# Token-major linear keys by DVE block transposes instead of TensorE transposes, quadratic keys written in place by ACT

## The edit

DVE takes the linear keys straight from PSUM, where the heads product left them: four block transposes for each unit, each of 32 partitions by four blocks of 32 tokens, write `lk` token-major. The four TensorE transposes, the DVE copy behind them and the tile `kl` are gone. ACT writes the quadratic keys to partitions 32 to 63 of `kb` itself, as it did for unit 0 alone, and the transfer from `kl` to `kb` is gone. On DVE, `linear_keys(u + 1)` now stands between the gate of unit u and the mix of unit u+1; for unit 0 it stands ahead of `mix(0)`, and `stats(2)` has moved from there to behind `low_part(1)`. `keys_by_values(u)` also waits until ACT has read all heads, since it writes to the same bank.

```diff
-        p_lk = p_kv = p_heads = ps[:, 2, :]
+        p_kv = p_heads = ps[:, 2, :]
...
             def linear_keys(u):
-                dve.wait_ge(lk_done, u + 1)
+
+                dve.wait_ge(heads_done, u + 1)
                 if u:
                     dve.wait_ge(kv_done, u)
-                dve.tensor_copy(lk[:].rearrange("p t d -> p (t d)"), p_lk[:, 0:NT * QK]
-                                ).then_inc(lk_ready, 1)
+                by_token = p_heads[3 * QK:P, :].rearrange("p (t q j) -> p q t j", q=P // BLOCK, j=BLOCK)
+                for q4 in range(P // BLOCK):
+                    dve.transpose(lk[q4 * BLOCK:(q4 + 1) * BLOCK, :, :], by_token[:, q4, :, :]
+                                  ).then_inc(lk_ready, 1)
...
             transposed_mixed()
-            stats(2)
+            linear_keys(0)
             mix(0)
 
             for u in range(units):
                 if u == 0:
-                    linear_keys(0)
                     low_part(1)
+                    stats(2)
                     variances(2)
...
                     out_norm(u - 1)
-                    linear_keys(u)
                     if u + 1 < units:
...
                     gate(u)
                     if u + 2 < units:
                         flip_ratios(u + 2)
+                    linear_keys(u + 1)
                     mix(u + 1)
                     feed_forward(u)
...
-            def first_heads():
-                act.wait_ge(heads_done, 1)
-                act.activation(kb[QK:2 * QK, :], p_heads[2 * QK:3 * QK, :], ACT.Identity).then_inc(k_copied, 16)
-                act.activation(qb[0:2 * QK, :], p_heads[0:2 * QK, :], ACT.Identity).then_inc(heads_ready, 1)
-                act.activation(kl[2 * QK:P, :], p_heads[2 * QK:P, :], ACT.Identity).then_inc(heads_ready, 1)
-                act.activation(lqs[0:QK, :], p_heads[0:QK, :], ACT.Identity).then_inc(heads_ready, 1)
-
             def move_heads(n):
                 act.wait_ge(heads_done, n + 1)
-                act.wait_ge(lk_done, n)
-                act.wait_ge(k_copied, 16 * n)
-                act.activation(kl[2 * QK:P, :], p_heads[2 * QK:P, :], ACT.Identity).then_inc(heads_ready, 1)
-                act.wait_ge(lq_ready, n)
-                act.wait_ge(scores_done, n)
+                if n:
+                    act.wait_ge(scores_done, n)
+                    act.wait_ge(lq_ready, n)
+                act.activation(kb[QK:2 * QK, :], p_heads[2 * QK:3 * QK, :], ACT.Identity).then_inc(heads_ready, 1)
                 act.activation(qb[0:2 * QK, :], p_heads[0:2 * QK, :], ACT.Identity).then_inc(heads_ready, 1)
-                act.wait_ge(heads_ready, 3 * n + 1)
-                act.dma_start(kb[QK:2 * QK, :], kl[2 * QK:3 * QK, :]).then_inc(k_copied, 16)
-                act.wait_ge(att_done, EC * n)
+                if n:
+                    act.wait_ge(att_done, EC * n)
                 act.activation(lqs[0:QK, :], p_heads[0:QK, :], ACT.Identity).then_inc(heads_ready, 1)
...
             def scores(u):
...
-                    pe.wait_ge(heads_ready, 1)
-                else:
-                    pe.wait_ge(heads_ready, 3 * u + 2)
-                pe.wait_ge(k_copied, 16 * (u + 1))
+                pe.wait_ge(heads_ready, 3 * u + 2)
...
-            def linear_keys(u):
-                pe.wait_ge(heads_ready, 3 * (u + 1))
-                for t in range(NT):
-                    last = pe.transpose(p_lk[:, t * QK:(t + 1) * QK], kl[3 * QK:P, tile(t)],
-                                        cst[3 * QK:P, C_ID + 3 * QK:C_ID + P])
-                last.then_inc(lk_done, 1)
-
...
             def keys_by_values(u):
                 pe.wait_ge(v_ready, 2 * (u + 1))
-                pe.wait_ge(lk_ready, u + 1)
+                pe.wait_ge(heads_ready, 3 * (u + 1))
+                pe.wait_ge(lk_ready, P // BLOCK * (u + 1))
...
             for u in range(units):
                 scores(u)
-                linear_keys(u)
                 if u + 1 < units:
                     transposes(u + 1)
```

More of the change, by code:

```diff
@@ L118, in block_kernel @@
         kb = sb("kb", [P, UNIT])
-        kl = sb("kl", [P, UNIT])
         lk = sb("lk", [P, NT, QK])
@@ L165, in block_kernel @@
         q_loaded = [sem(f"q_loaded{p}") for p in range(2)]
-        k_copied, lq_copied = sem("k_copied"), sem("lq_copied")
+        lq_copied = sem("lq_copied")
         y_stored = [sem(f"y_stored{p}") for p in range(2)]
@@ L183, in block_kernel @@
         qk_done, s_ready, Z_ready = sem("qk_done"), sem("s_ready"), sem("Z_ready")
-        heads_done, lk_done = sem("heads_done"), sem("lk_done")
+        heads_done = sem("heads_done")
         heads_ready, lk_ready = sem("heads_ready"), sem("lk_ready")
@@ L824, in _ @@
             silu_gate(0)
-            first_heads()
+            move_heads(0)
             for u in range(units):
```

## The computation

```python
xn = _layernorm(x)
# attention, on a = layer norm of xn with weights
qk = silu(a @ Wqk.T + bqk);  v = silu(a @ Wv.T + bv)
quad_q, lin_q, quad_k, lin_k = rope(qk * gamma[i] + beta[i])      # four heads, 32 wide
attn = relu(quad_q @ quad_k.T / 64 + bias) ** 2                   # per group of 64
quad_out = attn @ v
lin_kv = einsum('bgnd,bgne->bde', lin_k, v) / n                   # per sequence of 256
out = silu(a @ Wg.T + bg) * (quad_out + lin_q @ lin_kv)
attention = layernorm(out @ Wo.T + bo)
# feed-forward, on xn and xn shifted by one token
ffn = sigmoid(xr @ W_r) * (square(relu(xk @ W_k)) @ W_v)
return x + attention + ffn
```

## Where the time went without the edit

| what | before |
|---|---|
| time, median of 3 runs | 128.41 us (128.25 to 128.83) |
| profiled execution, its own time | 129.74 us |
| its span | 127.1 us |
| PE busy | 119.8 us, 94% of the span, 963 matmuls |
| PE weight loads busy | 94.7 us |
| DVE busy | 90.7 us, 71% |
| ACT busy | 94.5 us, 74% |
| POOL busy | 83.4 us, 66% |
| chain that ended last | PE 82%, ACT 10%, issue 4%, DVE 2% |

### One profiled run, no edit

The page is one execution under the profiler, slowest core; times in us unless marked ns, Lnnn a source line. Parts: engine busy times, 40 slices in busy tenths (PEclk is TensorE's granted clock), DMA queues, the critical chain, the costliest instruction groups (busy, mean ns, idle before and its releaser), DMA issues.

```text
span 127.1 us, 3007 instructions
## 1 busy us (share of the span) xinstructions
PE 119.8 (94%) x963; PEld 94.7 (75%) x963; DVE 90.7 (71%) x301; ACT 94.5 (74%) x194; POOL 83.4 (66%) x101
## 2 busy tenths in 40 slices
PE   6979999999999999999999999999999999999950
PEld 2445777788689978797679868997779767986940
DVE  0677997799757974887667875797485666478573
ACT  1638798996889788877889598978887783877240
POOL 5456349964995499476976499449948736665061
PEclk9999999999999999999999999999999999999996
DMA  4964320024021602033202502030204011100202
GB/s 113 286 128 160 95 103 8 0 71 139 5 85 30 166 11 88 14 95 101 60 27 53 154 8 83 21 103 0 83 10 104 19 41 41 46 0 0 85 0 85
DMA packets 12545, 8.64 MB, mean 68 GB/s; under 512 B 2193, under 2 KB 10898, under 8 KB 12530
## 3 DMA queue, kind: packets, MB, share of 16 engines
q1 hardware_dynamic: 10672, 6.80, 18.3%
q10 hardware_dynamic: 1858, 1.66, 5.2%
HBM read 5.36 MB, written 2.11 MB: 59 GB/s over the span
## 4 chain that ended last, share of the span: by engine, by line
PE 82%; ACT 10%; issue 4%; DVE 2%; ACTq 0%; POOL 0%; DVEq 0%; POOLq 0%
PE ps L1005 11%; PE ps L1035 9%; PE ps L997 6%; PE ps L977 6%; PE ps L987 6%; PE ps L934 5%; PE ps L871 4%; PE ps L902 4%; PE ps L909 4%; PE ps L1024 4%; PE ps L906 3%; PE ps L962 3%; PE ps L907 3%; PE ps L944 3%; PE ps L1014 3%
## 5 line engine op out<-in xcount | busy, mean ns | idle before, releaser
L344 POOL TENSOR_TENSOR lqs<-qb,lqs 32x512 fp32r<-32x512 f32 x8 | 10.3, 1293 | 13.4 <-ACT lqs L711 10.5
L1005 PEld LDWEIGHTS ps<-a,v 128*128 128x128 f32 x128 | 14.9, 191 | 3.3 <-issue 3.3
L1005 PE MATMUL ps<-a,v 128*128 128x128 f32 x128 | 16.4, 281 | 0.0
L1035 PE MATMUL ps<-wo,gated 128*128 128x128 f32 x128 | 15.7, 276 | 0.1
L1035 PEld LDWEIGHTS ps<-wo,gated 128*128 128x128 f32 x128 | 14.9, 192 | 0.3 <-issue 0.3
L374 POOL TENSOR_TENSOR rstd<-var,mhalf 128x4 f32<-128x4 f32 x7 | 7.1, 1018 | 10.6 <-DVE var L548 10.6
L527 DVE TENSOR_TENSOR gated<-ps,g 128x512 f32<-128x512 f32 x14 | 9.0, 686 | 7.1 <-PE ps L1014 7.1
L367 POOL TENSOR_TENSOR rest<-ffn,xb 128x512 f32<-128x512 f32 x8 | 10.2, 1280 | 5.4 <-DVE ffn L535 4.8
L906 PE MATMUL ps<-xhi,whi 128*128 128x512 f32 x24 | 12.9, 538 | 0.7 <-issue 0.7
L741 ACT ACTIVATE v<-ps 128x512 f32<-128x512 f32 x16 | 9.4, 594 | 5.1 <-PE ps L946 4.4
L296 POOL TENSOR_TENSOR rstd<-var,mhalf 128x8 f32<-128x8 f32 x7 | 11.6, 1655 | 1.8 <-DVE var L442 1.5
(11 more groups left out here) (108 smaller groups left out, 314.7 us busy)
## 6 DMA issues: line engine op xcount, KB each, us to landing
X<-in_x SPq DMA_DIRECT2D x7, 256.0 KB, 4.5
Q<-ratio_rows SPq DMA_DIRECT2D x7, 256.0 KB, 3.4
out_y<-Y SPq DMA_DIRECT2D x7, 256.0 KB, 2.2
lqs<-lqs ACTq DMA_DIRECT2D x8, 64.0 KB, 2.0
ratio_rows<-qT SPq DMA_DIRECT2D x28, 0.5 KB
kb<-kl ACTq DMA_DIRECT2D x7, 64.0 KB, 2.0
w<-in_weights SPq DMA_DIRECT2D x1, 320.0 KB, 9.8
w<-in_weights SPq DMA_DIRECT2D x1, 288.0 KB, 3.4
```

The source lines that it names most:

```text
L344: pool.tensor_tensor(lqs[QK:2 * QK, :], qb[0:QK, :], lqs[0:QK, :].bitcast(F32), ALU.subtract).then_inc(lq_ready, 1)
L1005: pe.matmul(p_att[:, c, tile(t)], v[:, t, c * P:(c + 1) * P], a2[:, t, :], start=(t == 0), stop=False, skip_group_check=True)
L1035: last = pe.matmul(bank[:, tile(t)], gated[:, c, tile(t)], wo[:, c, :], start=False, stop=(c == EC - 1), skip_group_check=True)
```

## Timing with the edit

The kernel now needs 4.4% more time.

With the change the kernel takes 134.42 us (134.07 to 136.37) against 128.62 us for the kernel before on the same chip: a ratio of 1.0445, 95% interval 1.0402 to 1.0487. It is slower by 5.8 us. The forecast was 126.1 us. Slow runs, at a lower mean granted clock (that of 136.37 us here, at 0.975 against 0.986 or 0.987 in the other three), are in the medians and ranges of this document but not in its ratios.

The account below looks back on a forecast made before the run. The prediction took TensorE to bound the kernel in units 1 to 7: removing 0.36 us of key transposes seven times saves 2.5 us, with DVE's added work absorbed by idle time, giving 126.1 us, range 125.3 to 127.6 us.

Parts of the forecast that it names:

- TensorE bounds the kernel, and its four key transposes are worth 0.36 us a unit: TensorE, units 1 to 7: its chain runs without a gap, and removing the key transposes takes 0.36 us from each.
- The transposes on DVE cost at most 1.1 us a unit: DVE: four block transposes at 0.28 us or a little less each replace one 0.28 us copy, 0.85 us more.
- DVE's 1.4 us of idle time in a unit: DVE, ahead of feed-forward product (0.68 us) and low part (0.76 us): the added work fits, some 0.6 us to spare.
- The strongest way to the other side: DVE: block transposes of 0.57 us lose 0.6 us a unit for 0.36 won, near 129.9 us; slower by over 0.5%: 0.09.
- Unit 0 gains nothing: Unit 0: statistics of unit 2 come later, POOL's power and rotary inputs start some 0.7 us later, cancelling any gain.
- Seven units that win 0.36 us each end at 126.1 us: Whole kernel: seven times 0.36 us, 2.5 us, is won as long as nothing else becomes the last to end.

## Looking back

### Why the prediction was wrong

The main cause: four block transposes of 1.4 us on DVE, put ahead of the two token-shift mixes, pushed the second mix (`xr`) into POOL's low queries. In seven of the eight units `xr` then took 1.76 us instead of 0.74, and that 1.02 us lay in a loop through DVE and POOL which became longer than TensorE's own work. A unit went from 13.81 to 14.65 us, and the kernel from 128.62 to 134.42 us. With two waits on POOL that only move its operations out of DVE's way, and all of the change kept, the unit took 13.67 us and the kernel 127.43 us, 1.3% less than the kernel before (ratio 0.9870, interval 0.9790 to 0.9951).

Step by step:

- **TensorE bounds the kernel, and its four key transposes are worth 0.36 us a unit.** Right. In a kernel that leaves the key transposes out behind unit 0, so that DVE did nothing in their place, a unit took 13.45 us instead of 13.81.
- **The transposes on DVE cost at most 1.1 us a unit.** Too low, the mechanism right: four took 1.38 us from first to last, 0.32 us each with 0.03 us between them, against 0.28 us for the DVE copy that served as the measure.
- **DVE's 1.4 us of idle time in a unit (0.68 us ahead of the feed-forward product, 0.76 us ahead of the low part) absorb this, with 0.6 us to spare, so TensorE doesn't wait.** This is the step that failed: TensorE, without a gap before, was idle for 0.67 us of a unit. It was wrong in two ways. First, only the length of the new work was counted, and not where it moves the work behind it. Before, `xr` on DVE ended 0.20 us ahead of POOL's low queries. The 1.38 us put ahead of the mixes made them meet, and the meeting cost 1.02 us, three quarters as much as the new work itself. Secondly, idle time on an engine was taken for time to spare. The 0.76 us ahead of the low part couldn't help: POOL waits for a DVE variance ahead of it, and the chain runs on from there through POOL's residual sum, its powers and the rotary input, and back to DVE by the ratio that it transposes. That loop took 14.65 us with the meeting; without it I estimate 14.65 - 1.02 = 13.63 us, just below the 13.81 us of before but above the 13.45 us that TensorE then needs. With the two waits on POOL the units took 13.59 and 13.75 us in turn, which fits the sum, though TensorE has 73% of the chain that ended last there, so the loop alone wasn't measured.
- **The strongest way to the other side was a transpose twice as slow as the copy.** The time did end on that side, by another way: the transposes were near their estimate, and what doubled was an instruction that the change doesn't touch.
- **Unit 0 gains nothing.** Near: POOL's power started 0.95 us later, counted from the first scores, instead of the 0.7 us forecast, and from the first scores to the second the changed kernel took 0.1 us more (14.77 against 14.64 us).
- **Seven units that win 0.36 us each end at 126.1 us; with a transpose twice as slow they end at 129.9 us.** The sums don't quite come out: from the 128.41 us measured before, 2.5 us less is 125.9 us, and seven times 0.24 us more is 130.1 us. These 0.2 us are small beside the miss of 8.3 us.

The trace of the kernel before held a sign of the meetings. In unit 0 the first mix, `xk`, took 1.99 us instead of the 0.71 us of unit 2. It ran beside POOL's square (`kact`) and the sum `xb` behind it, and ended 0.56 us after `xb`:

```profile
23.39 1.03 POOL L360 TENSOR_TENSOR kact<-kr 128x512 f32<-128x512 f32 x1
24.23 1.99 DVE L497 SCALAR_TENSOR_TENSOR xk<-step,vec,xnT 128x512 f32<-128x512 f32 x1
24.38 1.28 POOL L353 TENSOR_TENSOR xb<-X,row 128x512 f32<-128x512 f32 x1
```

That the place alone does it was shown from the other end: with everything of the old way kept and only four such transposes added at that place, a unit took 14.64 us and `xr` 1.76 us. And the meeting moves on if it isn't taken out of the loop. With one wait alone, which moved only the low queries, POOL's residual sum met DVE's first variance operation instead, which went from 0.22 to 0.79 us, and the unit took 14.21 us, 13.67 plus most of that. With the mixes ahead of the transposes the first mix met POOL's square (1.38 us) and the unit took 14.15 us.

The Trainium skill has this, in "SBUF — State Buffer", section "Who interferes with whom": a DVE instruction with two SBUF inputs contends with a GpSimd instruction that reads SBUF, and what they contend for is an exclusive lock. The traces agree: both mixes read two SBUF tiles, `xr` ended 0.55 us after the low queries, and with the mixes in front `xk` ended 0.55 us after the square, so most of the 0.74 us that a mix takes alone came only after the POOL operation. By the same section of the Trainium skill a DVE instruction with at most one SBUF input, outside its two-port modes, doesn't contend. The traces agree for two groups: the transposes, which read PSUM, took 0.32 us each beside POOL's square and behind it, and the feed-forward product, with one of its inputs in PSUM, took 0.69 us beside the low queries in the kernel before and while POOL was idle in the changed one. Two things in the traces are less simple. One SBUF input alone was no safety: the variance operation that took 0.79 us beside the residual sum has only one. And not every POOL instruction that reads SBUF held one up: in the kernel before the output sums, with two SBUF inputs, took 1.13 us for four beside POOL's power of eight columns (1.65 us), and 1.59 us in the changed kernel, where they began beside the sum `xb`.

What stays open: of the 5.4 us by which the spans of the two profiles differ, 1.1 us lie ahead of the first scores, where TensorE, after 0.73 us of idle time, ran at the lower clock level for some 3 us. The kernel before had the same idle time there and kept the full clock. The kernel with four transposes added to the old way showed the lower level too, though its program up to there is that of the kernel before, and the changed kernel with the two waits on POOL, whose start is that of the changed kernel, didn't show it. So it isn't tied to the change by these runs, and how often it takes part in the times wasn't measured. The pace of the units, on which the explanation rests, was read at full clock throughout.

### What to carry to other kernels

Before work is added to an engine, put the timelines of DVE and POOL beside each other and mark the DVE instructions that read two SBUF tiles, and short ones from SBUF to SBUF: where they stand a few tenths of a microsecond from a POOL operation, a shift can make them meet, which cost 0.6 to 1.0 us a unit here. An instruction whose time differs from unit to unit in the profile, as the first mix did before the change (1.99 and 0.71 us), is worth a look. A meeting off the loop matters less: in the version that took 127.43 us the output sums still took 1.41 to 1.59 us in most units, against 1.13 before. Count idle time as spare only after following the waits of the other engines around the loop. Where reordering the engine that got the work doesn't end the meetings (with the mixes put ahead of the transposes a unit still took 14.15 us), waits on the other engine can: here two waits on POOL brought the changed kernel from 134.42 to 127.43 us.

### What the runs showed of the hardware

- A held-up instruction shows as a long busy time and not as a wait: `xr` at 1.76 us has no idle time ahead of it, and only the chain of waits shows 1.68 us of "issue" there. The mean of a group against the same group in another run (745 to 1634 ns) gives it away.
- It isn't tied to size. A variance operation (`var`) of four columns, 0.17 us alone, took 0.79 us beside POOL's residual sum.
- It works both ways: the low queries, 1.27 us alone, took 1.63 us where they began while the first mix was still running.
- Two POOL operations in a row can hold up one DVE instruction: in unit 0, beside the square and `xb`, the first mix took 1.99 us before the change and 2.60 us with the transposes put late, against 0.71 us with POOL out of the way.
